# One decoder kernel: Float32r projections in cross attention, and the combine weights and the context's normalisation moved in the expert stage

## The diff under test

In the expert stage the matmul that spreads the combine weights is gone. The routing step writes the weights to DRAM as eight rows, and SyncE's queue brings, for each chunk, the rows that it needs, broadcast over the partitions, into one of four buffers. The down products run four chunks behind, not three. VectorE computes the context's statistics (chunks 6 to 9) and normalises the context in place (chunks 12 and 13). In cross attention only x is normalised; projections take three Float32r matmuls on high and low parts; the weights are split when the stage begins (ScalarE and VectorE), the activations on GpSimd for each batch. The ring of projected chunks shrinks from 12 to 8, and the mask is laid out with a batch on each partition, picked by a column of the identity.

```diff
-            engine_copy(K.combT[0:3 * NE, 512 * i:512 * i + 512], bank[i][0:3 * NE, 0:512])
+            engine_copy(rows[:, 512 * i:512 * i + 512], K.bank[i][0:NE]).then_inc(rows_s[i % 2], 1)
+
+        @block.sync
+        def _(sp):
+            for i in range(NG):
+                sp.wait_ge(rows_s[i % 2], i // 2 + 1)
+                sp.dma_start(K.comb_rows[:, 512 * i:512 * i + 512], rows[:, 512 * i:512 * i + 512]
+                             ).then_inc(K.comb_out, 16)
+            sp.wait_ge(K.comb_out, 16 * NG)
...
-            then(nc.vector.scalar_tensor_tensor(out=comb[:], in0=comb[:], scalar=2.5, in1=over(inverse[:]),
-                                                op0=ALU.mult, op1=ALU.mult))
-            then(nc.vector.tensor_copy(parts[:, :, 0:NE], comb[:]))
-            then(nc.vector.tensor_tensor(rest[:], comb[:], parts[:, :, 0:NE], ALU.subtract))
-            then(nc.vector.tensor_copy(parts[:, :, NE:2 * NE], rest[:]))
-            then(nc.vector.tensor_tensor(rest[:], rest[:], parts[:, :, NE:2 * NE], ALU.subtract))
-            nc.vector.tensor_copy(parts[:, :, 2 * NE:], rest[:]).then_inc(parts_s, 1)
+            nc.vector.scalar_tensor_tensor(out=comb[:], in0=comb[:], scalar=2.5, in1=over(inverse[:]),
+                                           op0=ALU.mult, op1=ALU.mult).then_inc(comb_s, 1)
...
-                    last = nc.tensor.transpose(bank[i][0:3 * NE, 128 * n:128 * n + 128], parts[:, 4 * i + n, :],
-                                               K.identb[:])
+                    last = nc.tensor.transpose(K.bank[i][0:NE, 128 * n:128 * n + 128], comb[:, 4 * i + n, :],
+                                               K.ident[:])
...
-        RING, PARTS, BACK = 3, 5, 3
+        RING, PARTS, BACK = 3, 6, 4
...
+        WIDE = 4
+        wide = sb("wide", [128, WIDE, 512])
+        g_ps, u_ps, yT_ps, y_ps = K.bank[0:2], K.bank[2:4], K.bank[6], K.bank[7]
+        g_p, u_p, wide_s = sem("gate_ps"), sem("up_ps"), [sem(f"wide{n}") for n in range(WIDE)]
...
+        arrivals = [0] * (NG * NEC)
+        for n in range(NG * NEC):
+            arrivals[n] = (arrivals[n - WIDE] if n >= WIDE else 0) + 16 * len(pieces(n % NEC))
+
+        @block.sync
+        def _(sp):
+            for n in range(NG * NEC):
+                wait(sp, h_s, n - (WIDE - 1))
+                for k, lo, hi in pieces(n % NEC):
+                    sp.dma_start(wide[lo:hi, n % WIDE, :],
+                                 K.comb_rows[k, 512 * (n // NEC):512 * (n // NEC) + 512].partition_broadcast(hi - lo)
+                                 ).then_inc(wide_s[n % WIDE], 16)
...
-                    if j == 3:
+                    if j == 5:
                         statistics(t - 1)
+                    if j == 10 and live(t, NG):
+                        wait(pool, agg_c, t * 4 + 4)
+                        nc.gpsimd.tensor_tensor(veps_c[:], mv_c[:, :, 1], K.eps[:, 0:4], ALU.add).then_inc(veps_c_s, 1)
+                        wait(pool, veps_c_s, t + 1)
+                        nc.gpsimd.tensor_tensor(rstd_c[:], veps_c[:], K.half[:, 0:4], ALU.pow).then_inc(rst_c, 1)
...
+                            m = t * NEC + j
+                            wait(dve, wide_s[m % WIDE], arrivals[m])
+                            nc.vector.tensor_tensor(hid[:, n % RING], up[:, b], wide[:, m % WIDE], ALU.mult
+                                                    ).then_inc(h_s, 1)
...
+                    if 6 <= j < 10 and live(t, NG):
+                        n = t * 4 + j - 6
+                        nc.vector.bn_stats(bn_c[:, j - 6], K.CTX[:, n, :]).then_inc(stat_c, 1)
+                        wait(dve, stat_c, n + 1)
+                        nc.vector.bn_aggr(mv_c[:, j - 6], bn_c[:, j - 6]).then_inc(agg_c, 1)
+                    if j >= 12 and live(t, NG):
+                        wait(dve, rst_c, t + 1)
+                        for k in range(2 * (j - 12), 2 * (j - 12) + 2):
+                            nc.vector.tensor_scalar(K.CTX[:, t * 4 + k, :], K.CTX[:, t * 4 + k, :], mv_c[:, k, 0:1],
+                                                    rstd_c[:, k:k + 1], ALU.subtract, ALU.mult).then_inc(ctx_s, 1)
...
-                        if j < NEC:
-                            wait(pe, h_s, t * NEC + max(j - 1, 0))
-                            nc.tensor.matmul(c_ps[b][:], K.expert_ofb[:, c:c + 128], K.combT[:, bass.ds(t * 512, 512)],
-                                             start=True, stop=True).then_inc(c_p, 1)
...
-    QK = [(1, K.wq1, 0), (1, K.wq1, 512), (1, K.wkv1, 0), (1, K.wkv1, 512), (0, K.wkv1, 0), (0, K.wkv1, 512)]
-    V = [(1, INNER), (1, INNER + 512), (0, INNER), (0, INNER + 512)]
+    KV = INNER
+    QK = [(1, 0), (1, 512), (1, KV), (1, KV + 512), (0, KV), (0, KV + 512)]
+    V = [(1, KV + INNER), (1, KV + INNER + 512), (0, KV + INNER), (0, KV + INNER + 512)]
...
-        bn = sb("bn", [S, 2, 6])
-        mv = sb("mv", [S, 2, 2, 2])
-        veps = sb("veps", [S, 2, 2])
-        rstd = sb("rstd", [S, 2, 2])
+        bn = sb("bn", [S, 6])
+        mv = sb("mv", [S, 2, 2])
+        veps = sb("veps", [S, 2, 1])
+        rstd = sb("rstd", [S, 2, 1])
         bn2 = sb("bn2", [S, 6])
         mv2 = sb("mv2", [S, 2, 2])
         veps2 = sb("veps2", [S, 2, 1])
         rstd2 = sb("rstd2", [S, 2, 1])
-        zn = sb("zn", [S, 2, 2, D])
+        zn = sb("zn", [S, 2, D])
         nT = sb("nT", [D, 2, 2, S])
-        nT2 = sb("nT2", [D, 2, 2, S])
-        sq = sb("sq", [S, 2, 512])
+        nTp = [sb(f"nT_part{n}", [D, 4, 2, S], F32R) for n in range(2)]
+        w_p = [sb(f"w_part{n}", [D, 3 * INNER], F32R) for n in range(2)]
+        oT = K.w_raw[:, 0:2 * INNER].rearrange("p (b c s) -> p b c s", b=2, c=C)
+        sq = K.w_raw[:, 2 * INNER:3 * INNER].rearrange("p (b n) -> p b n", b=2)
         ss = sb("ss", [S, NC, 8])
...
-        qk = sb("qk", [S, 2, NC, 512])
+        RING = 8
+        qk = sb("qk", [S, RING, 512])
...
+                    if c == 1 and live(t - 1, NB):
+                        i, b = t - 1, (t - 1) % 2
+                        wait(pool, nT_s, i + 1)
+                        wait(pool, v_p, (i - 3) * 4)
+                        nc.gpsimd.tensor_copy(nTp[0][:, i % 4], nT[:, b]).then_inc(nTh_s, 1)
+                        wait(pool, nTh_s, i + 1)
+                        nc.gpsimd.tensor_tensor(nTp[1][:, i % 4], nT[:, b], nTp[0][:, i % 4].bitcast(F32), ALU.subtract
+                                                ).then_inc(nTp_s, 1)
                     if c == 0:
...
             nc.vector.tensor_scalar(K.qg[:], K.colsx[:, 5:6], float(DH1) ** 0.5, None, ALU.mult).then_inc(prep, 1)
+            for n in range(3):
+                c = slice(INNER * n, INNER * n + INNER)
+                dve.wait_ge(wh_s, n + 1)
+                nc.vector.tensor_tensor(w_p[1][:, c], K.w_raw[:, c], w_p[0][:, c].bitcast(F32), ALU.subtract).then_inc(w_s, 1)
             dve.wait_ge(mask_in, 16)
             dve.wait_ge(mzero, 1)
-            nc.vector.tensor_scalar(mrow[0:1], mask8[:], -1.0, 1e30, ALU.add, ALU.mult).then_inc(prep, 1)
+            nc.vector.tensor_scalar(mrow[0:NB], mask8[:], -1.0, 1e30, ALU.add, ALU.mult).then_inc(prep, 1)
 
             def body(t, p):
...
                     if s == 1 and live(i, NB):
-                        nc.vector.bn_stats(bn[:, 0], K.CTX[:, i, :]).then_inc(stat, 1)
-                        nc.vector.bn_stats(bn[:, 1], K.X[:, i, :]).then_inc(stat, 1)
+                        nc.vector.bn_stats(bn[:], K.X[:, i, :]).then_inc(stat, 1)
                         wait(dve, rst, i - 1)
-                        for n in range(2):
-                            wait(dve, stat, i * 2 + (n + 1))
-                            nc.vector.bn_aggr(mv[:, b, n], bn[:, n]).then_inc(agg, 1)
+                        wait(dve, stat, i + 1)
+                        nc.vector.bn_aggr(mv[:, b], bn[:]).then_inc(agg, 1)
                     if s == 4 and live(i, NB):
                         wait(dve, rst, i + 1)
                         wait(dve, n_p, i - 1)
-                        for n, src in enumerate((K.CTX, K.X)):
-                            last = nc.vector.tensor_scalar(zn[:, b, n], src[:, i, :], mv[:, b, n, 0:1],
-                                                           rstd[:, b, n:n + 1], ALU.subtract, ALU.mult)
-                        last.then_inc(zn_s, 1)
+                        nc.vector.tensor_scalar(zn[:, b], K.X[:, i, :], mv[:, b, 0:1], rstd[:, b],
+                                                ALU.subtract, ALU.mult).then_inc(zn_s, 1)
                     i, b = t - 1, (p - 1) % 2
                     if s == 2 and live(i, NB):
                         wait(dve, n_p, i + 1)
                         wait(dve, y_p, i - 5)
...
+            for n in range(3):
+                c = slice(INNER * n, INNER * n + INNER)
+                nc.scalar.copy(w_p[0][:, c], K.w_raw[:, c]).then_inc(wh_s, 1)
+            act.wait_ge(w_s, 3)
...
+            def product(dst, i, src, c0):
+
```

(79 more changed lines are left out.)

53 lines of the change are left out of this document (17 added, 36 removed).

## The program it belongs to

```python
# third block: combine is (tokens, 8), zero but for the two chosen experts
g = silu(einsum('td,edf->etf', x, w_gate)) * einsum('td,edf->etf', x, w_up)    # F = 176
expert_out = einsum('etf,efd->etd', g, w_down)
y = einsum('te,etd->td', combine, expert_out) + swiglu_mlp(x, sw_gate, sw_up, sw_down)
x = layernorm(x + y)
...
# fifth block: x is the context here, latents the running x
xn = layernorm(x, ln_x_g, ln_x_b)
ln = layernorm(latents, ln_l_g, ln_l_b)
q = ln @ Wq                                          # 128 -> 1024
kv = concatenate([xn @ Wkv, ln @ Wkv], axis=1)       # 128 -> 2048, keys and values
qn, kn = rmsnorm(q per head) * scale, rmsnorm(k per head)
attn = softmax(where(mask, qn @ kn.T, -max))
out = (attn @ v) @ Wout + bout
```

## The kernel as it stood

| | |
|---|---|
| Median of 3 runs | 1800.4 us (1797.7 to 1800.56) |
| The profiled execution | 1804.15 us, span 1802.0 us |
| Busy over the span | TensorE 89%, VectorE 76%, ScalarE 65%, GpSimd 57% |
| TensorE busy, 340 to 350 us and 350 to 360 us (between context mix and experts) | 1.50 and 4.00 of 10 us |
| TensorE busy, 360 to 370 us (experts under way) | 10.00 of 10 us |
| TensorE busy, 620 to 630 us (experts to recurrence) | 1.04 of 10 us |
| TensorE busy, 810 to 820 us (cross attention filling) | 9.01 of 10 us |
| TensorE busy, 1680 to 1690 us (quantised MLP begins) | 2.63 of 10 us |

### One profiled run, no edit

The page is one execution under the profiler, slowest core; times in us unless marked ns, Lnnn a source line. Parts: engine busy times, 40 slices in busy tenths (PEclk is TensorE's granted clock), DMA queues, the critical chain, the costliest instruction groups (busy, mean ns, idle before and its releaser), DMA issues. The chain is left out here.

```text
span 1802.0 us, 35746 instructions
## 1 busy us (share of the span) xinstructions
PE 1599.3 (89%) x11762; PEld 1106.1 (61%) x11788; DVE 1364.8 (76%) x3356; ACT 1167.1 (65%) x2997; POOL 1032.5 (57%) x1380
## 2 busy tenths in 40 slices
PE   5999997599999778659999999999999999998565
PEld 3666665377777557625666666666666666666332
DVE  3777774667676658759988988988988988886685
ACT  3777774354545367447777777777777777764485
POOL 2444544156556547576666666666666666650287
PEclk9999999799999979979999999999999999999655
DMA  7200000000000000000000000000000000000000
GB/s 202 67 2 2 2 2 2 1 1 1 1 1 1 1 1 1 1 0 1 1 2 1 1 1 1 1 1 1 1 1 1 1 1 2 1 2 1 4 23 23
DMA packets 25896, 16.42 MB, mean 9 GB/s; under 512 B 4617, under 2 KB 25073, under 8 KB 25586
## 3 DMA queue, kind: packets, MB, share of 16 engines
q1 hardware_dynamic: 25714, 14.14, 2.9%
HBM read 12.04 MB, written 2.10 MB: 8 GB/s over the span
## 5 line engine op out<-in xcount | busy, mean ns | idle before, releaser
L1437 ACT ACTIVATE e_prob<-psum,e_neg_max 128x256 f32<-128x256 f32 x512 | 235.5, 471 | 193.5 <-DVE e_neg_max L1322 131.4
L1270 POOL TENSOR_TENSOR e_rs<-e_ssm,minus_half 128x8 f32<-128x8 f32 x192 | 339.9, 1770 | 16.0
L1322 DVE TENSOR_REDUCE e_neg_max<-psum 128x2 f32<-128x512 f32 x256 | 163.0, 679 | 74.9 <-PE psum L1515 74.9
L796 POOL TENSOR_TENSOR c_hid_part<-wg,c_hid_part 128x512 fp32r<-128x512 f32 x112 | 144.8, 1296 | 118.3 <-ACT c_hid_part L853 117.8
L1268 POOL TENSOR_SCALAR e_ssm<-e_ss 128x8 f32<-128x8 f32 x192 | 58.1, 303 | 253.3 <-DVE e_ss L1342 253.2
L1556 PEld LDWEIGHTS psum<-ident,e_qk 128*128 128x128 f32 x768 | 93.3, 141 | 128.2 <-issue 120.9
L1532 PE MATMUL psum<-ident,e_prob 128*128 128x128 f32 x1024 | 161.9, 281 | 7.9 <-DVE e_probT L1328 7.7
L371 ACT ACTIVATE a_prob<-psum,a_neg_max 128x128 f32<-128x128 f32 x512 | 139.2, 389 | 19.3 <-DVE a_neg_max L307 19.3
L1336 DVE TENSOR_SCALAR e_prob<-e_prob,e_rden 128x256 f32<-128x256 f32 x512 | 147.0, 351 | 4.5
L1515 PE MATMUL psum<-e_kT,e_qT 64*128 64x256 f32 x1024 | 145.9, 404 | 0.0
L1532 PEld LDWEIGHTS psum<-ident,e_prob 128*128 128x128 f32 x1024 | 112.7, 141 | 53.3 <-issue 53.0
(11 more groups left out here) (277 smaller groups left out, 3916.9 us busy)
## 6 DMA issues: line engine op xcount, KB each, us to landing
ctx_tok<-in_ctx SPq DMA_DIRECT2D x4, 512.0 KB, 8.0
out_dram<-f_xo SPq DMA_DIRECT2D x32, 64.0 KB, 1.5
x_tok<-in_x SPq DMA_DIRECT2D x4, 448.0 KB, 6.6
wkv<-in_L_xattn_Wkv SPq DMA_DIRECT2D x1, 1024.0 KB, 7.5
expert_of<-in_c_expert_of SPq DMA_DIRECT2D x1, 704.0 KB, 6.6
wg<-in_L_ffn_w_gate SPq DMA_DIRECT2D x1, 704.0 KB, 4.5
wu<-in_L_ffn_w_up SPq DMA_DIRECT2D x1, 704.0 KB, 5.7
wd<-in_L_ffn_w_down SPq DMA_DIRECT2D x1, 704.0 KB, 6.7
```

The lines of the kernel that those rows point to most:

```text
L796: nc.gpsimd.tensor_tensor(hidp[1][:, n % PARTS], hid[:, n % RING], hidp[0][:, n % PARTS].bitcast(F32), ALU.subtract).then_inc(hl_s, 1)
L1270: nc.gpsimd.tensor_tensor(rs[:, c], ssm[:, c], K.half[:, 0:8], ALU.pow).then_inc(rs_s, 1)
L1322: nc.vector.tensor_reduce(neg_max[:, b4, h0:h0 + 3:2], score[odd][:].rearrange("q (h k) -> q h k", h=2), AX, ALU.max, negate=True).then_in ...
L1437: last = nc.scalar.activation(prob[:, b4, h], score[odd][:, 256 * n:256 * n + 256], ACT.Exp, bias=neg_max[:, b4, h:h + 1], accum_out=den[: ...
```

## Measured

Run time went up by 1.7%.

The changed kernel takes 1831.4 us (median of 4 runs, 1829.9 to 1832.6) against 1800.5 us before (4 runs, 1797.7 to 1801.7). The ratio is 1.017, 95% interval 1.016 to 1.019: it is 31 us slower, where 53 us less were forecast. The profiled execution has a span of 1830.8 us against 1802.0.

A forecast was written before the change was run, and what follows sets the result against it. The prediction took TensorE to bound both changed stages, with VectorE the next limit in cross attention. From 1800.4 us: 45 off for projections, 3 on for splitting weights, 14 off for experts, 3 on for the detour: 1747 us, range 1730 to 1767.

The forecast's parts named there:

- TensorE bounds both stages: Experts and cross attention: TensorE sets the time, busy for 99% and 99.5% of the stretches at a granted clock of 1.00.
- VectorE's 87%: Cross attention: VectorE is the next limit, about 92% once the stretch is 6% shorter; some waits behind it expected.
- Float32r projections: Cross attention: a product takes 0.69 us, not 0.86; over 320 products at most 54 us go, 45 counted.
- Experts: Expert stage: dropping the weight-broadcast matmul from 88 steps saves 20 us at most; 14 counted, as VectorE's spare time is uneven.
- the normalising operations in the expert stage: Expert stage: 32 new ones for the context, 0.77 us each, fall with their statistics among shorter steps.
- The detour of the combine weights: Combine weights go through DRAM: about 3 us more, once, less the removed three-part split.
- Splitting the projection weights: Serial work before cross attention's products: about 5 us, 3 us net with the mask cheaper to lay out.
- late broadcasts: Expert stage: 88 broadcasts of 256 KB miss a 2.1 us step, losing 62 us; kernel about 1,850 us; slower given 0.05.

## Review

### Why the prediction was wrong

It forecast 1747 us; the kernel took 1831.4 and was 31 us slower than before.

**The main cause is a collision of VectorE and GpSimd in cross attention.** That stage is a pipeline over 32 batches, one turn for each. In each turn VectorE normalises four groups of probabilities, 1.14 us each. In the changed kernel one group in four takes 2.64 us, because it falls on three wide GpSimd operations on SBUF (a scaling of 128x512, and the new cast and subtraction that split the activations), and the turn grows from 27.10 to 28.06 us. With one wait added, so that GpSimd starts them after that group, every group took 1.14 us, the turn 26.57 and the kernel 1789.2 us: 42 us less than the changed kernel, with all of its arithmetic. The prediction had no term for this: it counted nothing for the two operations that GpSimd got. The Trainium skill's page "SBUF — State Buffer", section "Who interferes with whom", has it that GpSimd shares a pair of SBUF ports with VectorE, and that a VectorE operation in a two-port mode and a GpSimd operation exclude each other for a whole instruction. The trace agrees for the wide operations: the group ended at 1209.10 us, behind the last of the three at 1208.95. It differs for GpSimd's power operation on 128x8 elements: a group of 1.14 us, as long as a free one, stood wholly inside one of 1.78 us.

**"TensorE bounds both stages" was the step of the prediction that failed.** It was read from a busy share of 99.5%. TensorE was indeed nearly full, with about 26.6 us of work of its own in a turn of 27.10 by the starts of its work, but the turn did not follow it down. In seven kernels the turn was VectorE's busy time of a turn (23.4 to 24.9 us) plus 3.1 to 3.4 us in which VectorE waited, whether TensorE was busy for 99.5% of the stretch or for 87%. Leaving out one matmul in three of each projection took 2.3 us a turn from TensorE, and the kernel got only 6 us faster, of 74 taken away; some 4 us more went to a lower granted clock there. That run shows it for the changed kernel. In the kernel before, no run took work from TensorE or from VectorE alone, so which of the two held 27.10 us there isn't shown. VectorE's 87% with waits that return in every turn was a sign of a second limit nearly as near, and the prediction had that number and counted 9 us for it.

**Float32r projections: 54 us at most, 45 counted.** The price of a product was right for TensorE: with the transposes ahead of it, it took 0.165 us less than in Float32, 1.6 us a turn and about 50 us in all. It went to the wrong engine. With the excess of the slow group taken out, the turn was 26.74 us with Float32 projections and 26.57 with Float32r: 0.17 us a turn, some 5 us in all. This is an estimate, as no kernel with Float32 projections and a context normalised early ran without the collision. By it, most of what the change can gain here, 0.36 of 0.53 us a turn, comes with the changes around the projections. VectorE's busy time of a turn fell by 0.4 us, from 23.8 to 23.4, so the context work that left it is the likeliest of them; it wasn't tried alone. The collision cost 1.5 us a turn on top.

**The same shift can collide without any new operation.** With the Float32 projections put back and nothing split, one group in four still took 1.96 us and the kernel 1814.4. With the split's two operations added to the kernel before, no group grew, and it took 1806.1 us. It is the phase of two instruction lists that matters, and the change moved it by shortening both.

**Experts: 14 us off counted, 4 to 8 us on measured.** The 88 matmuls did go, but VectorE's second multiplication now has both operands in SBUF and takes 1162 ns in place of 688, 42 us more over the stage, and VectorE is busy for 89% of it, 66% before. With the matmul put back it took 688 ns again, and the kernel 1832.5 us, the same as with the DMA: the 20 us of TensorE time bought nothing. The rows agree with the same page of the Trainium skill, "SBUF — State Buffer", and the same section, by which a VectorE operation with two SBUF inputs contends with a GpSimd operation that reads SBUF: the multiplication took 1.56 us beside GpSimd's subtraction and 0.69 beside its small power operation, and all 62 of 88 that took over 1.0 us began while a subtraction was under way. With the matmul and a drain of three chunks the stage was still 5.2 us longer than before, so the context's normalisation, at 820 ns an operation, is likely to be most of the growth; no run left it out alone. About 1 us is clock: the granted clock was 0.59 on average from 360 to 364 us, just after TensorE had stood idle for 3.2 us ahead of the stage, and two products there took 1.28 us each in place of 0.69.

**Right in the prediction, and its smaller terms:** the normalising operations in the expert stage do cost about 0.8 us each. The detour of the combine weights cost 1.0 us, from the last router matmul to the first gate product (19.5 us, 18.4 before; up to 20.7 in the other kernels that have it), where 3 were counted. Splitting the projection weights, 3 us net counted, cost nothing, as the mask's cheaper layout paid for it: from the stage's first VectorE instruction to its first transpose it took 6.6 us, 6.7 before, though from there to the first output product it took 2.2 us more (109.4 against 107.2). A broadcast of 256 KB took 3.3 us at the median, longer than a step of 2.1 us as the prediction feared, but the four buffers hid that, with 3.2 us waited for broadcasts in all. So the way to a slower kernel that it named, late broadcasts, did not occur.

### What to carry to other kernels

When two engines are near full, find the period of the loop and see whose busy time plus fixed waits makes it up; a TensorE that is 98% full can still fail to shorten the period when work is taken from it. Read the cost of a matmul together with what stands ahead of it. Compare the duration of one unchanged instruction between traces: if the same shape grows, look at what GpSimd does at that moment, and order the two by a wait before anything else is rewritten. Work moved off TensorE isn't free when it puts both operands of a VectorE operation into SBUF beside a busy GpSimd.

### What the hardware showed beside this

GpSimd's power operation on 128x8 elements, 1.65 to 1.81 us long in the changed kernel, did not hold VectorE up, unlike its wide operations. In the kernel with the added wait, a free group stands right inside one, here on VectorE's timeline and GpSimd's:

```profile
1206.25 1.14 DVE L1382 TENSOR_SCALAR e_prob<-e_prob,e_rden 128x256 f32<-128x256 f32 x4
```

```profile
1205.66 1.78 POOL L1306 TENSOR_TENSOR e_rs<-e_ssm,minus_half 128x8 f32<-128x8 f32 x1
```

Three Float32r matmuls of 512 columns took 0.69 us in the expert stage, where such products follow one another, and 0.79 from start to start between Float32 transposes. Of this 0.08 us is time that the transposes ahead show less: their last one is 0.03 us from the next start, where it is 0.11 ahead of a Float32 product. And in the changed kernel nearly every turn took 28.05 to 28.07 us: the collision, once there, came back in each of them. In the kernel before, a group took 1.93 us once, and it did not come back.
